# Attention values of a head pair as one visit of 512 columns, with the matmuls around it in another order

**Profiler page.** One profiled execution on the slowest core, in us unless ns is written; L12 is line 12 of the kernel. 1 busy time (PEld: TensorE's weight loads), 2 busy tenths in 40 slices (PEclk: granted clock), 3 DMA queues, 4 the chain that ended last, 5 costly groups with the idle time before them and its releaser, 6 DMA issues.

```text
span 2351.4 us, 46191 instructions
## 1 busy us (share of the span) xinstructions
PE 2186.8 (93%) x16224; PEld 1585.9 (67%) x16224; DVE 1589.8 (68%) x3140; ACT 1548.3 (66%) x3721; POOL 1716.6 (73%) x1702
## 2 busy tenths in 40 slices
PE   4489579999999999999999999999999999998697
PEld 4379546666666666666666666666666666665696
DVE  7546346777777777777777777777777777765464
ACT  4223257777777777777777777777777878775231
POOL 5736467777787878787878787878787878775354
PEclk9999779999999999999999999999999999999798
DMA  8355222111212121212121212121212121211242
GB/s 263 124 171 176 80 63 64 46 55 46 64 50 64 51 64 46 64 46 64 46 64 46 64 46 64 50 64 51 64 46 68 42 68 41 64 41 42 101 151 83
DMA packets 99381, 170.77 MB, mean 73 GB/s; under 512 B 17360, under 2 KB 35152, under 8 KB 98832
## 3 DMA queue, kind: packets, MB, share of 16 engines
q1 hardware_dynamic: 88912, 144.59, 19.2%
q0 software_dynamic: 10240, 23.22, 2.8%
HBM read 36.38 MB, written 47.48 MB: 36 GB/s over the span
## 4 chain that ended last, share of the span: by engine, by line
PE 80%; POOL 3%; ACT 1%; DVE 1%; DMA 1%; issue 1%; SPq 0%; DVEq 0%; ACTq 0%; POOLq 0%
PE ps L937 19%; PE ps L922 19%; PE ps L909 18%; PE ps L894 7%; PE ps L958 5%; PE ps L950 3%; PE ps L849 3%; PE ps L833 2%; POOL ql L515 1%; ACT probs L667 1%; PE ps L871 1%; PE ps L789 1%; DMA rope_t<-rope_t 1%; PE ps L876 1%; POOL qk L510 0%
## 5 line engine op out<-in xcount | busy, mean ns | idle before, releaser
L1281 DVE TENSOR_REDUCE negmax<-ps 128x2 f32<-128x1024 f32 x512 | 613.8, 1219 | 255.7 <-PE ps L909 254.2
L667 ACT ACTIVATE probs<-ps,negmax 128x512 f32<-128x512 f32 x1024 | 697.7, 689 | 85.3 <-DVE negmax L1281 79.5
L922 PE MATMUL ps<-ident,probs 128*128 128x128 f32 x4096 | 541.3, 275 | 3.2 <-ACT arena L675 1.5
L922 PEld LDWEIGHTS ps<-ident,probs 128*128 128x128 f32 x4096 | 459.4, 141 | 94.0 <-ACT arena L675 50.3
L501 POOL TENSOR_TENSOR qk<-rope_t,rope 128x512 f32<-128x512 f32 x256 | 328.0, 1284 | 260.0 <-ACT rope_t L653 240.5
L937 PE MATMUL ps<-arena,ckv 128*64 128x256 f32 x4096 | 498.5, 385 | 0.9 <-DVE arena L1288 0.9
L1288 DVE COPY arena<-ps 128x512 f32<-128x512 f32 x512 | 352.7, 689 | 96.3 <-PE ps L922 95.3
L937 PEld LDWEIGHTS ps<-arena,ckv 128*64 128x64 f32 x4096 | 271.4, 136 | 154.5 <-issue 42.6
L515 POOL TENSOR_TENSOR ql<-qk,qh 128x512 fp32r<-128x512 f32 x256 | 328.2, 1304 | 50.6 <-ACT qh L660 50.5
L510 POOL TENSOR_TENSOR qk<-qk,rope_t 128x512 f32<-128x512 f32 x256 | 327.7, 1280 | 36.7
L675 ACT COPY arena<-ps 128x512 f32<-128x512 f32 x512 | 303.7, 593 | 75.9 <-PE ps L922 75.9
(11 more groups left out here) (138 smaller groups left out, 2721.2 us busy)
## 6 DMA issues: line engine op xcount, KB each, us to landing
rope_t<-rope_t SPq DMA_DIRECT2D x512, 128.0 KB, 2.1
stack<-parts SPq DMA_DIRECT2D x64, 256.0 KB, 4.2
slot_rows<-zeros SPq DMA_DIRECT2D x8, 1290.0 KB, 8.1
arena<-slot_rows SPq DMA_DIRECT2D x16, 516.0 KB, 5.0
slot_rows<-zeros SPq DMA_DIRECT2D x1, 5200.0 KB, 21.4
arena<-slot_rows SPq DMA_DIRECT2D x16, 260.0 KB, 3.9
expert_rows<-zeros SPq DMA_DIRECT2D x16, 256.0 KB, 3.4
w1s<-in_w SPq DMA_DIRECT2D x16, 256.0 KB, 3.6
```

What stands on the lines that cost most here:

```text
L667: act.activation(probs[:, v % 2 * 2 + h, :], ps[:, S_BANK + v % 2 * 2 + h, :], ACT.Exp, bias=negmax[:, v % 2, h:h + 1], accum_out=den[:, p ...
L922: last = pe.transpose(ps[:, T_BANK + h, c * P:(c + 1) * P], probs[:, v % 2 * 2 + h, c * P:(c + 1) * P], ident[:, :])
L1281: nc.vector.tensor_reduce(negmax[:, v % 2, :], ps[:, S_BANK + v % 2 * 2:S_BANK + v % 2 * 2 + 2, :], AX, ALU.max, negate=True).then_inc(a_m ...
```

**Timings so far.**

| | before |
|---|---|
| time, median of 3 runs | 2352.73 us (2351.96 to 2352.82) |
| the profiled execution's own time | 2353.17 us |
| span of its trace | 2351.4 us |
| granted TensorE clock, mean | 0.980 |
| TensorE busy (matmul) | 2186.8 us, 93% |
| GpSimd busy | 1716.6 us, 73% |
| VectorE busy | 1589.8 us, 68% |
| ScalarE busy | 1548.3 us, 66% |
| share of TensorE in the chain of work that ended last | 80% |
| share of GpSimd in that chain | 3% |

**Reference program.**

```python
# x: 16 batches x 512 tokens x 128 values, f32
x = x + 0.5 * ffn(layernorm(x))                       # 8 experts, top-1 routing with a capacity
x = x + attention(layernorm(x), ...)                  # the part that the change touches
x = x + 0.5 * ffn(layernorm(x))

def attention(x, ...):                                # 16 heads of 64
    h = layernorm(x) * ln_scale + ln_bias
    c_q, c_kv = h @ w_down_q.T, h @ w_down_kv.T       # 64 latent values each
    q, k, v = up_q(c_q), up_k(c_kv), up_v(c_kv)       # to 16 heads x 64
    q, k = rope(q), rope(k)
    scores = einsum('bhqd,bhkd->bhqk', q, k) / 8
    attn = softmax(scores)                            # 512 x 512 for each head
    out = einsum('bhqk,bhkd->bhqd', attn, v)
    return out.reshape(b, s, 1024) @ w_out.T + residual
```

**Change tried.** In each step, TensorE's work stands in a new order. Before: scores 0, up, turn 3 of the pair before, up, scores 1 and 2, spread, turn 0, values (second half) of the pair before, turn 1, project of the pair before, scores 3, side matmul, turn 2, values (first half). After: scores 0, up, turn 3 of the pair before, up, scores 1 and 2, spread, turn 0, side matmul, all values of the pair before at 512 columns, turn 1, scores 3, project of the pair before, turn 2. On ScalarE the exponentials of tile 2 and the rounding `high` now stand before `evac` of tile 1, and the side work is regrouped. On VectorE the maxima of tile 3 stand before `add_out`, and most side work stands before `values_out`. On GpSimd two small jobs change places between the first two steps of a batch.

```diff
--- before.py
+++ after.py
@@ -553,9 +553,9 @@
                     pool.wait_ge(a_s, n * 4)
                 if n + 1 < STEPS:
                     rotate(n + 1, (n + 1) % 2)
-                if c == 1 and b > 0:
+                if c == 0 and b > 0:
                     rsqrt(b - 1)
-                if c == 0 and b > 1:
+                if c == 1 and b > 1:
                     slots(b - 2, b % 2 * 2)
                 if c in (4, 5) and b > 1:
                     scatter(f, b - 2, b % 2 * 2, range(c % 4 * 2, c % 4 * 2 + 2))
@@ -670,7 +670,7 @@
 
             def evac(n, par, v):
 
-                act.wait_ge(a_pv, n * 2 + 2)
+                act.wait_ge(a_pv, n + 1)
                 act.wait_ge(a_t, n * 8 + (2 * v + 5))
                 act.copy(pT[:, par, 0, :, v * P:(v + 1) * P],
                          ps[:, T_BANK, :].rearrange("p (c q) -> p c q", c=GT)).then_inc(a_pTa, 1)
@@ -697,7 +697,18 @@
                     spread_out(n - 1)
                 exps(n, par, 1)
                 evac(n, par, 0)
+                exps(n, par, 2)
                 if c == 2 and route:
+                    later_rows_T(b - 1)
+                if c == 4 and prep:
+                    l_hT_out(b + 1)
+                if c == 6 and prep:
+                    l_out_v(b + 1)
+                if n + 1 < STEPS:
+                    for z in range(2):
+                        high(n + 1, z)
+                evac(n, par, 1)
+                if c == 1 and route:
                     later_rows(b - 1)
                 if c == 3 and prep:
                     l_norm_again(b + 1)
@@ -705,21 +716,9 @@
                     l_norm(b + 1)
                 if c == 5 and route:
                     exps_of_logits(ffn[1], b - 1)
-                evac(n, par, 1)
-                exps(n, par, 2)
-                if n + 1 < STEPS:
-                    for z in range(2):
-                        high(n + 1, z)
+                if c == 6 and route:
+                    x_rows(b - 1)
                 exps(n, par, 3)
-
-                if c == 2 and route:
-                    later_rows_T(b - 1)
-                if c == 3 and route:
-                    x_rows(b - 1)
-                if c == 4 and prep:
-                    l_hT_out(b + 1)
-                if c == 6 and prep:
-                    l_out_v(b + 1)
                 evac(n, par, 2)
 
             f = ffn[0]
@@ -923,18 +922,17 @@
                                             probs[:, v % 2 * 2 + h, c * P:(c + 1) * P], ident[:, :])
                     last.then_inc(a_t, 1)
 
-            def values(n, half):
+            def values(n):
 
                 par, b = n % 2, n // PAIRS
-                if n % PAIRS == 0 and half == 0:
+                if n % PAIRS == 0:
                     pe.wait_ge(l_ckv, b + 1)
 
-                pe.wait_ge(a_pTa, n * 4 + (2 * half + 2))
-                pe.wait_ge(a_pTb, n * 4 + (2 * half + 2))
-                q = slice(half * HALF, (half + 1) * HALF)
+                pe.wait_ge(a_pTa, n * 4 + 4)
+                pe.wait_ge(a_pTb, n * 4 + 4)
                 for t in range(GT):
                     for h in range(2):
-                        last = pe.matmul(ps[h * LAT:(h + 1) * LAT, O_BANK, q], ckv[:, b % 2, t, :], pT[:, par, h, t, q],
+                        last = pe.matmul(ps[h * LAT:(h + 1) * LAT, O_BANK, :], ckv[:, b % 2, t, :], pT[:, par, h, t, :],
                                          start=(t == 0), stop=(t == GT - 1))
                 last.then_inc(a_pv, 1)
 
@@ -983,8 +981,6 @@
                 f = ffn[1]
 
                 scores(n, n % 2, 0)
-                if n >= 1:
-                    freed(n - 1)
                 if n + 1 < STEPS:
                     up(n + 1, 0)
                 if n >= 1:
@@ -998,14 +994,7 @@
                     spread(n - 1, n + 1 < STEPS)
                 turn(n, 0)
                 if n >= 1:
-                    values(n - 1, 1)
-                turn(n, 1)
-                if n >= 1:
-                    project(n - 1)
-
-                scores(n, n % 2, 3)
-                if n >= 1:
-                    pe.wait_ge(a_add, n + 2)
+                    pe.wait_ge(a_bcs, n)
                 if c == 2 and route:
                     rows_T(f, b - 1, (b - 1) % 2 * 2, M_BANK)
                 if c == 3 and route:
@@ -1018,8 +1007,15 @@
                     l_down_v(b + 1, M_BANK)
                 if c == 7 and route:
                     count(f, b - 1, M_BANK)
+                if n >= 1:
+                    values(n - 1)
+                turn(n, 1)
+
+                scores(n, n % 2, 3)
+                freed(n)
+                if n >= 1:
+                    project(n - 1)
                 turn(n, 2)
-                values(n, 0)
 
             pe.wait_ge(s_early, 16 * N_EARLY)
             f = ffn[0]
@@ -1054,15 +1050,14 @@
             pe.wait_ge(s_wr, 1)
 
             pe.sem_inc(a_y, 2)
-            pe.sem_inc(a_pv, 4)
+            pe.sem_inc(a_pv, 2)
             pe.sem_inc(a_t, 4)
             for z in range(2):
                 up(0, z)
             for n in range(STEPS):
                 pair(n)
-            freed(STEPS - 1)
             turn(STEPS - 1, GT - 1)
-            values(STEPS - 1, 1)
+            values(STEPS - 1)
             spread(STEPS - 1, False)
             project(STEPS - 1)
 
@@ -1283,7 +1278,7 @@
 
             def evac(n, par, v):
 
-                dve.wait_ge(a_pv, n * 2 + 2)
+                dve.wait_ge(a_pv, n + 1)
                 dve.wait_ge(a_t, n * 8 + (2 * v + 6))
                 nc.vector.tensor_copy(pT[:, par, 1, :, v * P:(v + 1) * P],
                                       ps[:, T_BANK + 1, :].rearrange("p (c q) -> p c q", c=GT)).then_inc(a_pTb, 1)
@@ -1306,7 +1301,7 @@
 
                 dve.wait_ge(a_y, n + 1)
                 dve.wait_ge(a_bcs, n + 1)
-                dve.wait_ge(a_pv, n * 2 + 6)
+                dve.wait_ge(a_pv, n + 3)
                 nc.vector.tensor_tensor(oT[:, par, :], ps[:, O_BANK, :], bcs[:, :], ALU.mult).then_inc(a_o, 1)
 
             def add_out(n, b):
@@ -1326,42 +1321,40 @@
                 maxima(n, 1)
                 maxima(n, 2)
                 evac(n, par, 0)
+                if c == 0 and b > 1:
+                    places(f, b - 2)
+                if c == 1 and prep:
+                    l_add(b + 1)
+                if c == 2 and prep:
+                    l_sums(b + 1)
+                    spreads(1, l_sum, b + 1, l_var)
+                if c == 3 and route:
+                    logits(f, b - 1, M_BANK)
+                if c == 4 and route:
+                    tops(f, b - 1)
+                if c == 5 and route:
+                    firsts(f, b - 1)
+                if c == 5 and prep:
+                    l_out(b + 1)
+                if c == 6 and route:
+                    dve.wait_ge(f.row, b)
+                    weights(f, b - 1, (b - 1) % 2 * 2)
+                if c == 7 and route:
+                    counted(f, b - 1, M_BANK)
                 if n >= 1:
                     values_out(n - 1, 1 - par)
-                if c == 0 and b > 1:
-                    places(f, b - 2)
-                if c == 1 and route:
-                    spreads(0, f.stat, b - 1, f.var)
-                if c == 2 and prep:
-                    l_sums(b + 1)
-                if c == 5 and route:
-                    firsts(f, b - 1)
                 evac(n, par, 1)
+                maxima(n, 3)
                 if n >= 1:
                     add_out(n - 1, (n - 1) // PAIRS)
                 if c == 0 and route:
                     dve.wait_ge(a_add, n + 2)
                     sums(lambda j: xt(b - 1, j), 0, f.stat)
-                if c == 1 and prep:
-                    l_add(b + 1)
-                if c == 2 and prep:
-                    spreads(1, l_sum, b + 1, l_var)
-                if c == 4 and route:
-                    tops(f, b - 1)
+                    spreads(0, f.stat, b - 1, f.var)
                 if c == 5 and route:
                     hots(f, b - 1)
-                maxima(n, 3)
-                if c == 5 and prep:
+                if c == 6 and prep:
                     l_plus(b + 1)
-                if c == 6 and route:
-                    dve.wait_ge(f.row, b)
-                    weights(f, b - 1, (b - 1) % 2 * 2)
-                if c == 3 and route:
-                    logits(f, b - 1, M_BANK)
-                if c == 5 and prep:
-                    l_out(b + 1)
-                if c == 7 and route:
-                    counted(f, b - 1, M_BANK)
                 evac(n, par, 2)
 
             f = ffn[0]
```

**Outcome.** Slower: a run takes 0.57% more time than it did.

| | before | after |
|---|---|---|
| time, median of 4 runs | 2352.78 us | 2367.07 us (2365.52 to 2368.6) |
| ratio, after to before | | 1.0057, 95% interval 1.0045 to 1.0069 |
| span of the trace | 2351.4 us | 2366.8 us |
| granted TensorE clock, mean | 0.980 | 0.979 |

The change made the kernel slower by 14 us, 0.57%. The mean granted clock is the same to 0.001 in both traces, so it has no part in this.

A forecast was written before the change was run, and what follows sets the result against it. The prediction took TensorE to bound attention: 2352.7 us, less 26 for the merged value visit, plus 12 for side work overrunning before turn 3, about 2338 us, 8 times in 10 between 2310 and 2360.

The forecast's parts named there:

- TensorE bounds attention: In attention TensorE holds 80% of the chain of work that ended last; the change is worth what leaves its sequence.
- About 0.2 us less a step, 26 us: On TensorE, one value visit instead of two was to save about 0.2 us in each of 128 steps, 26 us.
- the gaps between short matmuls: Within TensorE's value visits; together with the change of work estimated at 0.1 to 0.2 us of a 1.88 us visit.
- Waiting for the ScalarE copy: Transposes behind the other half-visit begin 0.17 us after the copy their weight load needs; a little of that visit's start may be waiting.
- the change of work: TensorE switching to and from value matmuls, paid once when merged; 0.1 to 0.2 us together with gaps between short matmuls.
- GpSimd isn't the bound: GpSimd's wait for ScalarE's rounding should shrink, but GpSimd does not bound the kernel, so nothing was counted.
- The short stretch between turn 2 and turn 3: Slack behind the copy of tile 2 shrinks from 1.2 to about 0.5 us or less; side work overruns, costing 12 us.
- The strongest way to the other side: Copies of tiles 1 and 2 hold up TensorE's transposes 0.35 us in a mean step, 45 us, giving about 2371 us.

**Why the prediction was wrong.**

The forecast was 2338 us (2310 to 2360), faster; the kernel took 2367.07 us, 0.57% slower. **The main cause is a collision of VectorE and GpSimd that the new order brought about.** In the fourth step of a batch, GpSimd's two cos products and VectorE's two copies of the reciprocals (128x256 f32, SBUF to SBUF) now run at the same time. The copies take 2.60 us in place of 0.50, and the transposes that spread the reciprocals, and all of TensorE behind them, come 1.5 us late in each of 15 batches, 22 us. With one wait added that holds GpSimd back until the copies are done, and nothing else changed, the copies took 0.49 us, that step went from 16.05 to 14.56 us, and the time fell to 2350.22 us, the level of before. A second cost is nearly as large: side work of VectorE and ScalarE in front of the transposes of the last tile, about 1.2 us in the second and third step of a batch together, some 19 us by an estimate from the steps' times. The change gains 28 us elsewhere, so without either of the two costs there would have been no loss.

- *TensorE bounds attention, and the change is worth what it takes out of TensorE's sequence, less new waits.* Right as a frame: every difference shows up as a start on TensorE that came earlier or later.
- *About 0.2 us less a step, 26 us.* Right in size: the five steps without new waits became 0.18 to 0.33 us shorter, 0.22 in the mean, 28 us for 128 steps. The two visits of the value matmuls, 1.88 us each, became one of 3.59. Of the sources that it named, the gaps between short matmuls count for almost nothing: with the 512 columns issued as two runs of 256 at the same place the visit took 3.61 us. Waiting for the ScalarE copy isn't seen either: the half-visits in front of scores, which wait for no such copy, took 1.88 us as well, also where the GpSimd halves for these scores had been ready for 0.3 us or more. What is left is the change of work, 0.15 us of the 0.17.
- *GpSimd isn't the bound, so nothing is counted for the wait that it loses.* This step failed. The wait of GpSimd's low halves for ScalarE's rounding fell from 50.6 to 0.3 us over the execution, and GpSimd ran ahead of TensorE: in the fourth step its products began 3.37 us behind the first scores instead of 4.37, and VectorE's copies, which begin 3.4 to 3.5 us behind them, lost their 0.43 us of distance. It is this step alone, because ten small GpSimd operations for the next batch's layer norm stand just before these products, which then run back to back; in the undisturbed steps the copies fall almost wholly between the two products. An engine off the critical path became faster, and cost 1.5 us each time it met another.
- *The short stretch between turn 2 and turn 3 costs 0.1 us a step, 12 us.* The mechanism was right, the size too small: about 19 us. In an undisturbed step the copy of tile 2 ended 0.08 us before the transposes of tile 3, so the slack was about zero and not 0.5 us, and side work in that stretch (four bn_stats and four bn_aggr, 1.25 us, on VectorE; four row scalings, 1.65 us, on ScalarE) made turn 3 0.5 to 0.6 us late in the second and third step, with 0.36 us more behind it for the scores of tile 2. With this side work moved to other places and the collision left in, the kernel took 2352.81 us, 14 us less than the change, although the moved work brought a new delay of about 0.7 us into the third step; some 4 of the 14 us came from a collision that was 0.30 us shorter. In all, the waits cost 42 us (the gain of 28 plus the measured loss of 14) where 12 were forecast.
- *The strongest way to the other side: late copies of tiles 1 and 2 in a mean step, about 2371 us.* The time was close by luck, for another reason: the largest wait was not for these copies, and the waits stood in three steps of eight and not in the mean one.

With the collision and the moved side work both removed the kernel took 2341.62 us, 0.43% (0.26 to 0.60) faster than before. So the new order on TensorE gains, and what went with it on the other engines took the gain and more.

The collision fits the Trainium skill ("SBUF — State Buffer", section "Who interferes with whom"): VectorE and GpSimd share a pair of SBUF ports as an exclusive lock, a copy in a 2-port mode needs it for the whole instruction, and "Issue order, not op shape, decides who blocks." The trace agrees: GpSimd began 0.11 us ahead, and VectorE's two copies ended 0.15 us behind the end of the two products. That the copy ran in such a mode isn't seen in a record.

**What to carry to other kernels.**

When a reorder takes a wait away from an engine that is not the bound, work out where its next instructions land in time, and look whether a VectorE copy from SBUF to SBUF stands there: 0.4 us of distance was all that kept these two apart, and one semaphore wait on the engine with slack, put where the copy is urgent, bought 17 us. Where side work differs from step to step, time the steps by their place in the cycle before and after; the mean (14.41 to 14.55 us here) hid five gains and three losses. And count the slack of a stretch for the step with the longest side work in it, not for a clean one.

**What the runs showed of the hardware.**

VectorE's copies of 128x256 f32 take 0.28 to 0.29 us each when no GpSimd product runs, and up to 1.35 us when a GpSimd product of two SBUF operands (128x512 f32, 1.28 us) has begun before them. In an undisturbed step the first copy begins about 0.25 us before such a product ends, and took 0.40 to 0.44 us. One wait of GpSimd for the copies, and they took 0.49 us for both in place of 2.60. It goes the other way too. In the second step of a batch VectorE adds two SBUF operands (L1255), and the GpSimd sum that began 0.02 us later took 1.79 us instead of 1.28:

```profile
680.51 0.68 DVE L1255 TENSOR_TENSOR x<-x,stage 128x512 f32<-128x512 f32 x1
680.53 1.79 POOL L510 TENSOR_TENSOR qk<-qk,rope_t 128x512 f32<-128x512 f32 x1
```

VectorE's reductions of scores, which read PSUM, took 1.21 to 1.23 us beside GpSimd's products as at other times. And on TensorE the change from one kind of work to the next cost more than the splitting of matmuls: two visits apart took 3.76 us, the same matmuls back to back 3.61, and half as many of twice the length 3.59.
